# Conditioner denominators in PSUM banks, and one PSUM bank for the experts' first product

## What was changed

The denominators of the first two jobs are written by their backward scan into PSUM: the chunks of the first job into ps_gate and ps_o[1] in turn, those of the second into ps_o[1]. The numerators of the first job go to ps_up. While these jobs run, all down products use ps_o[0] alone (groups 0 to 11), and from group 12 on both banks again. Among the experts the denominators go to ps_up, so the first products of all experts use ps_gate; that product is issued last in its step, behind the second product of the expert before, the spread and the norms, and waits until VectorE has read the expert before it. One weight unit of the second quarter moves ahead of the first h tile.

```diff
--- before.py
+++ after.py
@@ -46,7 +46,8 @@
 def unit_order(steps):
 
     first = weight_units(0)
-    units = first[:10] + [("y", 0, 0), first[10], ("y", 0, 1), first[11], ("y", 0, 2), ("y", 0, 3)]
+    ahead = [w for q in range(1, 4) for w in weight_units(q)]
+    units = first[:10] + [("y", 0, 0), first[10], ("y", 0, 1), first[11], ("y", 0, 2), ("y", 0, 3)] + ahead[:1]
     begins, homes = [], []
     for n, (b, q, i) in enumerate(steps):
         for nb in range(1, 4):
@@ -58,7 +59,8 @@
         homes.append(len(units))
         units.append(("h", b, q, i))
         if b == 0 and q < 3:
-            units += weight_units(q + 1)[3 * i:3 * i + 3]
+            at = 1 + 12 * q + 3 * i
+            units += ahead[at:at + 3]
     return units, begins, homes
 
 
@@ -133,6 +135,7 @@
     UNITS, BEGINS, HOMES = unit_order(STEPS)
     NU = len(UNITS)
     LASTS = BEGINS[-1]
+    SHARED = 12
     COND = conditioner_steps(BEGINS)
     COND_AT = [min(u for u, (k, _) in COND["f"].items() if k == j) for j in range(6)]
     LATE = late_conditioner_steps()
@@ -253,6 +256,22 @@
             if KC <= j < KC * (NB + 2):
                 return ek[c % 2], fT[:, :], eu, ekv[:, :]
             return late_e[:, c % 2, 0, :], late_f[:, c % 2, 0, :], late_e[:, c % 2, 1, :], late_f[:, c % 2, 1, :]
+
+        def denominator_of(j, c):
+
+            if j < KC:
+                return (ps_gate, ps_o[1])[c % 2][:, :]
+            if j < KC * 2:
+                return ps_o[1][:, :]
+            if j >= KC * (NB + 2):
+                return ps_up[:, :]
+            return chunk_buffers(j, c)[0]
+
+        def numerator_of(j, c):
+
+            if j < KC:
+                return ps_up[:, :], ps_up[:, :]
+            return chunk_buffers(j, c)[3], num[:, :]
 
         def split_home(part, a):
             k = part % 4
@@ -400,6 +419,10 @@
                 return yT[:, :, :, P * unit[2]:P * unit[2] + P].rearrange("p a k t -> p (a k) t")
             return hT[N_OF[unit] % 4].rearrange("p a k t -> p (a k) t")
 
+        def sums_of(k):
+
+            return ps_o[(k + 1) % 2 if k >= SHARED else 0][:, :]
+
         def constant_of(u):
 
             return ps_o[2][:, :]
@@ -679,7 +702,7 @@
                 act.wait_ge(s_cd, j * NCD + 4)
                 if j:
                     act.wait_ge(s_ce, j * NCE)
-                inverse_of(j, chunk_buffers(j, c)[0])
+                inverse_of(j, denominator_of(j, c))
 
             def cond_ini(layer, j, c, b, which):
 
@@ -940,7 +963,7 @@
 
             def cond_a2(layer, j, c, b):
                 at = j * NCD
-                e, _, _, ekv_ = chunk_buffers(j, c)
+                ekv_ = chunk_buffers(j, c)[3]
                 dd = decay(layer, j, c, b)
                 dve.wait_ge(s_pu, j * NPU + 1)
                 v.tensor_tensor_scan(fwd_n[:, :], dd, ekv_, 0.0, ALU.mult, ALU.add).then_inc(s_cd, 1)
@@ -949,23 +972,29 @@
                     v.tensor_tensor(ini[:, 0:1], fwd_n[:, T - 1:T], gb[:, layer, c, b:b + 1], ALU.mult).then_inc(s_ini, 1)
                 dve.wait_ge(s_ini, j * 2 + 1)
                 dve.wait_ge(s_cd, at + 1)
-                v.tensor_tensor_scan(e[:, ::-1], dd, fwd_d[:, ::-1], ini[:, 1:2], ALU.mult, ALU.add).then_inc(s_cd, 1)
+                if j >= KC:
+                    dve.wait_ge(s_ce, j * NCE)
+                elif j >= 2:
+                    dve.wait_ge(s_ce, (j - 1) * NCE)
+                v.tensor_tensor_scan(denominator_of(j, c)[:, ::-1], dd, fwd_d[:, ::-1], ini[:, 1:2], ALU.mult, ALU.add).then_inc(s_cd, 1)
 
             def cond_a3(layer, j, c, b):
                 at = j * NCD
-                e, f_, eu_, ekv_ = chunk_buffers(j, c)
+                _, f_, eu_, _ = chunk_buffers(j, c)
+                den = denominator_of(j, c)
+                back, num_ = numerator_of(j, c)
                 dd = decay(layer, j, c, b)
                 k = kb[:, layer, c, b:b + 1]
                 dve.wait_ge(s_cd, at + 3)
-                v.scalar_tensor_tensor(out=e, in0=e, scalar=k, in1=eu_,
+                v.scalar_tensor_tensor(out=den, in0=den, scalar=k, in1=eu_,
                                        op0=ALU.mult, op1=ALU.add).then_inc(s_cd, 1)
                 dve.wait_ge(s_ini, j * 2 + 2)
-                v.tensor_tensor_scan(ekv_[:, ::-1], dd, fwd_n[:, ::-1], ini[:, 0:1], ALU.mult, ALU.add).then_inc(s_cd, 1)
-                dve.wait_ge(s_pu, j * NPU + 2)
                 if j:
                     dve.wait_ge(s_ce, j * NCE)
+                v.tensor_tensor_scan(back[:, ::-1], dd, fwd_n[:, ::-1], ini[:, 0:1], ALU.mult, ALU.add).then_inc(s_cd, 1)
+                dve.wait_ge(s_pu, j * NPU + 2)
                 dve.wait_ge(s_cd, at + 5)
-                v.scalar_tensor_tensor(out=num[:, :], in0=ekv_, scalar=k, in1=f_,
+                v.scalar_tensor_tensor(out=num_, in0=back, scalar=k, in1=f_,
                                        op0=ALU.mult, op1=ALU.add).then_inc(s_cd, 1)
 
             def cond_min(j, c):
@@ -978,7 +1007,7 @@
 
             def quotient(layer, j, c, b, y_free, at):
 
-                e = chunk_buffers(j, c)[0]
+                e = denominator_of(j, c)
                 dve.wait_ge(s_rd, j + 1)
                 v.scalar_tensor_tensor(out=e, in0=e, scalar=1e-8, in1=rd[:, :],
                                        op0=ALU.max, op1=ALU.mult).then_inc(s_ce, 1)
@@ -995,7 +1024,8 @@
             def cond_b(j, c, b, y_free):
                 dve.wait_ge(s_th, j + 1)
                 dve.wait_ge(s_cd, j * NCD + 6)
-                v.scalar_tensor_tensor(out=num[:, :], in0=th[:, c % 2, :], scalar=1.0, in1=num[:, :],
+                num_ = numerator_of(j, c)[1]
+                v.scalar_tensor_tensor(out=num[:, :], in0=th[:, c % 2, :], scalar=1.0, in1=num_,
                                        op0=ALU.add, op1=ALU.mult).then_inc(s_ce, 1)
                 quotient(0, j, c, b, y_free, j * NCE + 2).then_inc(s_ce, 1)
 
@@ -1063,7 +1093,7 @@
                 b, i, _, n = GROUPS[k]
                 dve.wait_ge(s_down, n + 1)
                 dve.wait_ge(s_xres[i], 16 * b + 16)
-                v.scalar_tensor_tensor(out=x_res[:, i, :], in0=ps_o[k % 2][:, :], scalar=2.0 ** -(KH + KW),
+                v.scalar_tensor_tensor(out=x_res[:, i, :], in0=sums_of(k), scalar=2.0 ** -(KH + KW),
                                        in1=x_res[:, i, :], op0=ALU.mult, op1=ALU.add).then_inc(s_x1, 1)
 
             def split_low(part):
@@ -1129,7 +1159,6 @@
                 did(v.tensor_tensor(cm, cm, mx[:, :].unsqueeze(2).to_broadcast(over_e),
                                     ALU.mult))
 
-            ps_e = (ps_gate, ps_up)
 
             def expert(b, e):
 
@@ -1137,7 +1166,7 @@
                 dve.wait_ge(s_cbs, b * NE + (e + 1))
                 if e >= 4 or not (isinstance(b, int) and b == 0):
                     dve.wait_ge(s_mlo, b * NE + (e - 3))
-                v.scalar_tensor_tensor(out=ms[:, e % 4, :], in0=ps_e[e % 2][:, :], scalar=2.0 ** -KM,
+                v.scalar_tensor_tensor(out=ms[:, e % 4, :], in0=ps_gate[:, :], scalar=2.0 ** -KM,
                                        in1=cbs[:, e % 2, :], op0=ALU.mult, op1=ALU.mult).then_inc(s_m, 1)
 
             def finish(b):
@@ -1315,9 +1344,11 @@
                 landed(("h", b, q, i))
                 if b == 0 and i == 0:
                     pe.wait_ge(s_tw_lo, W_OF[2, q, 3] + 1)
-                if g == GROUPS[k][2] and k >= 2:
-                    pe.wait_ge(s_x1, k - 1)
-                split_product(ps_o[k % 2][:, :], lambda a, n: hT[g % 4][:, a, n, :], lambda c, n: wd[:, q, c, n, :],
+                if g == GROUPS[k][2] and k >= 1:
+                    pe.wait_ge(s_x1, k - 1 if k >= SHARED else k)
+                if k == SHARED:
+                    pe.wait_ge(s_ce, 2 * KC * NCE)
+                split_product(sums_of(k), lambda a, n: hT[g % 4][:, a, n, :], lambda c, n: wd[:, q, c, n, :],
                               4, g == GROUPS[k][2], g == GROUPS[k][3], s_down)
 
             def weight_parts(u):
@@ -1370,11 +1400,11 @@
                 ins.then_inc(s_cb, 1)
 
             def first(b, e):
-                if e < 2 and isinstance(b, int) and b == 0:
-                    pe.wait_ge(s_silu if e == 0 else s_h, 16 * NB)
+                if b or e:
+                    pe.wait_ge(s_m, b * NE + e)
                 else:
-                    pe.wait_ge(s_m, b * NE + (e - 1))
-                split_product(ps_e[e % 2][:, :], lambda a, k: wa[:, a, k, RANK * e:RANK * e + RANK],
+                    pe.wait_ge(s_silu, 16 * NB)
+                split_product(ps_gate[:, :], lambda a, k: wa[:, a, k, RANK * e:RANK * e + RANK],
                               lambda c, k: turned_y(b)[:, c, k, :], KC, True, True, s_e1)
 
             def second(b, e, tiles=range(NT)):
@@ -1411,24 +1441,21 @@
                     cond_x((NB + b + 1) * KC + c, c, ps_m)
                 if following and e == AT_LOGITS:
                     logits(b + 1)
-                if 1 < after < NB * NE:
-                    if after % NE == 0:
```

(15 more changed lines are left out.)

## What the kernel has to compute

```python
def bi_wkv(r, k, v, w, u, time_emb):              # the conditioner: r = x, k = v = side input
    tf = sigmoid(sum(time_emb, -1))
    decay = exp(-exp(w)) * (0.5 + 0.5 * tf)
    ek = exp(minimum(k, 30.0));  ekv = ek * v
    nf, df = forward scan of (ekv, ek):  a = a * decay + in
    nb, db = the same scan run backward
    euk = exp(minimum(u + k, 30.0))
    num = nf + nb - ekv + euk * v
    den = df + db - ek + euk
    return sigmoid(r) * (num / maximum(den, 1e-08)) * (0.8 + 0.2 * tf)

def ffn0(y):                                       # layer 0; dq: quantise and dequantise fp8, blocks of 32
    h = silu(dq(y) @ dq(gate_w).T) * (dq(y) @ dq(up_w).T)
    return dq(h) @ dq(down_w).T

def ffn1(y):                                       # layer 1
    w = softmax((y / norm(y)) @ router_w);  combine = top 2 of 8, renormalised
    return sum over e of combine[:, e] * (y @ Wa[e] @ Wb[e])

x = x + ffn0(bi_wkv(x, side, side, w0, u0, cond))
x = x + ffn1(bi_wkv(x, side, side, w1, u1, cond))
```

## The kernel as it stood

| what | value |
|---|---|
| measured time, median of 3 | 1008.34 us (1007.86 to 1008.77) |
| the profiled execution | 1008.49 us, span 1006.8 us |
| busy: TensorE, VectorE, ScalarE, GpSimd | 83%, 79%, 56%, 55% |
| chain that ended last | PE 51%, DVE 20%, ACT 11%, issue 9%, POOL 5%, DMA 3% |

### Its profile

How to read it: one execution, slowest core, us unless ns; L and a number is a source line. 1 busy time by engine, 2 the same in 40 slices (tenths; PEclk the granted TensorE clock), 3 DMA queues, 4 the chain that set the end, 5 groups by cost and what they waited for, 6 DMA issues and landing times.

```text
span 1006.8 us, 11862 instructions
## 1 busy us (share of the span) xinstructions
PE 834.1 (83%) x3920; PEld 417.6 (41%) x3920; DVE 798.9 (79%) x1251; ACT 567.9 (56%) x869; POOL 553.9 (55%) x467
## 2 busy tenths in 40 slices
PE   2224687877787999999999999999878968978998
PEld 1112343433343444444444444454334634634554
DVE  6997599898989998899888898877946798696221
ACT  6655546557577665666656676556526437535321
POOL 3445676757676666566566676563634624641421
PEclk9999989879899999999999999999989788788999
DMA  6121322314141262222422242222742002001011
GB/s 209 32 94 32 85 62 74 77 49 85 42 136 22 63 177 52 56 63 63 126 63 63 63 95 53 53 43 63 198 112 87 26 17 84 1 0 43 1 42 42
DMA packets 113453, 69.22 MB, mean 69 GB/s; under 512 B 89072, under 2 KB 93168, under 8 KB 112752
## 3 DMA queue, kind: packets, MB, share of 16 engines
q1 hardware_dynamic: 107616, 63.22, 24.7%
q10 hardware_dynamic: 5776, 5.24, 1.7%
HBM read 39.08 MB, written 8.39 MB: 47 GB/s over the span
## 4 chain that ended last, share of the span: by engine, by line
PE 51%; DVE 20%; ACT 11%; issue 9%; POOL 5%; DMA 3%; SPq 0%; DVEq 0%; ACTq 0%; POOLq 0%
PE ps_up L1245 15%; PE ps_gate L1245 14%; PE ps_o L1245 10%; PE ps_o L1389 5%; DVE ps_o L1047 2%; DVE qp L1023 2%; POOL qp L555 2%; PE ps_m L1351 2%; POOL qp L561 2%; DVE fwd_d L936 2%; DMA f_nat<-in_fside_BxSxS_dram 1%; DVE src L1036 1%; PE ps_t L1252 1%; ACT L860 1%; POOL split L566 1%
## 5 line engine op out<-in xcount | busy, mean ns | idle before, releaser
L561 POOL TENSOR_TENSOR qp<-qp,scale 128x512 f32<-128x512 f32 x128 | 134.1, 1047 | 187.9 <-DVE qp L1029 187.6
L555 POOL TENSOR_TENSOR qp<-src,rinv 128x512 f32<-128x512 f32 x128 | 152.5, 1191 | 89.2 <-DVE rinv L1060 87.2
L1245 PE MATMUL ps_gate<-wg,yT 128*128 128x512 f16 x768 | 189.5, 400 | 5.2 <-ACT silu L723 3.2
L1245 PE MATMUL ps_up<-wu,yT 128*128 128x512 f16 x768 | 177.6, 381 | 8.0 <-DVE src L1036 8.0
L1245 PE MATMUL ps_o<-wd,hx 128*128 128x512 f16 x768 | 178.8, 383 | 5.0 <-DMA hx<-split 4.9
L715 ACT ACTIVATE ps_o<-qp 128x512 f32<-128x512 f32 x128 | 76.8, 600 | 112.4 <-DVE qp L1029 111.8
L1245 PEld LDWEIGHTS ps_gate<-wg,yT 128*128 128x128 f16 x768 | 78.4, 103 | 99.1 <-issue 19.0
L1245 PEld LDWEIGHTS ps_up<-wu,yT 128*128 128x128 f16 x768 | 74.9, 98 | 98.1 <-DVE src L1036 11.5
L1245 PEld LDWEIGHTS ps_o<-wd,hx 128*128 128x128 f16 x768 | 75.5, 99 | 95.1 <-DMA hx<-split 6.9
L566 POOL TENSOR_TENSOR split<-qp,split 128x512 f16<-128x512 f32 x80 | 101.7, 1271 | 8.6 <-ACT split L708 8.5
L1047 DVE TENSOR_REDUCE ps_o<-src 128x16 f32<-128x512 f32 x128 | 88.3, 690 | 17.1 <-ACT src L730 12.0
(11 more groups left out here) (205 smaller groups left out, 1416.2 us busy)
## 6 DMA issues: line engine op xcount, KB each, us to landing
f_nat<-in_fside_BxSxS_dram SPq DMA_DIRECT2D x6, 1024.0 KB, 6.2
src<-in_L_ffn_gate_w_dram SPq DMA_DIRECT2D x16, 256.0 KB, 2.6
x_nat<-in_x_dram SPq DMA_DIRECT2D x4, 1024.0 KB, 8.2
x_res<-in_x_dram SPq DMA_DIRECT2D x16, 256.0 KB, 2.7
src<-in_L_ffn_up_w_dram SPq DMA_DIRECT2D x16, 256.0 KB, 2.7
src<-in_L_ffn_down_w_dram SPq DMA_DIRECT2D x16, 256.0 KB, 3.1
x_dram<-x_res SPq DMA_DIRECT2D x16, 256.0 KB, 2.8
x_nat<-x_dram SPq DMA_DIRECT2D x3, 1024.0 KB, 5.3
```

The source lines that it names most:

```text
L555: nc.gpsimd.tensor_tensor(blocks(qp[:, u % 4, :]), blocks(src[:, u % 4, :]), spread(rinv[:, u % 4, :]), ALU.mult).then_inc(s_qp, 1)
L561: nc.gpsimd.tensor_tensor(at, at, spread(scale[:, u % 4, :]), ALU.mult).then_inc(s_deq, 1)
L1245: ins = t.matmul(bank_, lhs(a, k), rhs(c, k), start=first and k == 0 and n == 0, stop=last and k == nk - 1 and n == 2)
```

## A guess before measuring

The prediction saw no single limit: TensorE nearly gapless in the middle, VectorE and its hand-overs with ScalarE setting the pace at both ends. Its terms, 16 + 2.5 + 7 - 5 = 20 us, gave 988 us, between 975 and 1000 us.

## Timing with the edit

The edit saved 3.7% of the run time.

The kernel after takes 972.24 us (970.91 to 972.93) against 1008.56 us for the kernel before in the same rounds: a ratio of 0.9625, 95% interval 0.9586 to 0.9664, or 36 us less. The predicted time was 988 us, with 975 to 1000 us as the range, so the direction was right and the gain nearly twice the forecast.

What follows compares the result with a forecast made beforehand.

Steps and rivals of the forecast that it cites:

- What an operation saves: Quotient operations with the denominator in PSUM: each falls from 1.12 to 1.47 us to 0.69 us, 20 us over 12 jobs.
- How much of it is on the path: VectorE was taken to be on the path for perhaps two thirds of the 25 us saved: 16 us.
- The weight unit: Ahead of the first hidden tile, where VectorE waits 7.3 us, one more weight unit fills about 2.5 us.
- The order: Among the experts, the chain from router's logits to ScalarE's table load gets some 2.5 us shorter, three times: 7 us.
- One bank, held until VectorE has read it: Among the experts, the next first product waits for VectorE's read and can lie open between two experts: 5 us lost.
- The strongest way to the other side: The 4.1 us product lies open in full in eight steps, 33 us against 25 us gained: 1016 us; slower had chance 0.05.

## Afterwards

### Why the prediction was too small, point by point

The main causes of the 36 us are two. The first is the denominators in PSUM, which freed VectorE from waiting for GpSimd's accesses to SBUF: the second of the three operations that form a quotient took 1.64 us beside a GpSimd product before and 0.70 us beside one after. With the early denominators and numerators put back in SBUF alone the kernel took 983.0 us, 10.8 us more than the kernel after; with the last denominators put back alone it took 981.0 us, 8.8 us more (13.5 us among the experts in a profile of its slowest run). The second is TensorE's new order among the experts: with two banks and the last denominators in SBUF, but the new order, the kernel took 979.8 us, and its profile is 11.3 us shorter among the experts than that of the kernel before. The moved weight unit adds 4.2 us in the step that it leaves and 8 us by the medians (980.4 us with it put back alone). One bank in place of two gives 1 to 6 us back. In the profiles these parts, to the end of the span, sum to 34.9 us of the 35.6 us gained, with the moments of lower clock in them: 8.4 (early), 8.1 (unit), 13.5 (last) and 11.3 (order), less 6.4 (one bank).

- **What an operation saves: right.** The prediction took 1.12 to 1.47 us down to 0.69 us for the quotient operations. They measure 0.70, 0.70 and 0.75 us. (Its 12 "jobs" are the 12 chunks of three jobs; the sum of 20 us is right.) It expected 25 us less work for VectorE in all, and VectorE was busy 21.5 us less. In the kernel before, the slow ones lie under a GpSimd operation (1.62 us against 0.69 us alone).
- **How much of it is on the path: the first step that failed.** VectorE was taken to be on the path for two thirds of the 25 us, 16 us, and the two thirds had no row behind them. With the early buffers back in SBUF the first turned tile of y comes 8.1 us later for 8.3 us more of VectorE's work: all of it. Among the experts seven of the eight quotient steps take 1.4 to 1.8 us longer with the denominators in SBUF, against 1.68 us by the rows: again nearly all of it. Together they were worth some 22 us in the profiles (10.1 us up to h tile 56 and 11.9 us in the quotient steps) and 20 us by the medians, so the discount was the step that failed. Only the second job fell short (1.3 us up to h tile 8 and 2.0 us up to h tile 56); why is not shown.
- **The weight unit: the second step that failed.** It was priced at 2.5 us, the part of VectorE's gap that VectorE's own work would fill. It is to be priced where it was taken out: from h tile 11 to 12 the time fell from 16.3 us to 11.6 us, and in front it cost nothing. With the unit put back alone the kernel took 980.4 us (974.09 to 982.0), and in its profile that step took 15.8 us, 4.2 us more, and the stage up to h tile 56 was 6.5 us longer. Of these, 3.0 us arose in one step at a granted clock of 0.87 against 1.00, so how much beyond 4.2 us is the unit's own stays open.
- **The order: mechanism right, size too small.** The prediction took the 4.1 us product out of the chain ahead of ScalarE's table load and set 2.5 us for each of three logits steps, 7 us. Those steps measured 4.0, 5.7 and 3.6 us shorter with the new order and two banks, about the whole product and not a part of it. In the second of them the logits products ahead also ran faster, 3.71 us against 6.97 us, at a higher granted clock. To the end of the kernel the order was worth 11.3 us in place of 7 us; a part of it came with a mean granted clock of 0.94 among the experts against 0.90 before.
- **One bank, held until VectorE has read it: the sum took 5 us off, and the runs show 1 to 6 us.** With the last denominators in SBUF, the kernel took 981.0 us with one bank and 979.8 us with two, and the two profiles lie 6.4 us apart, 4.8 us of it in steps with a lower granted clock. The step had the right sign; its size is not settled.
- **The strongest way to the other side** supposed that with one bank the product lies open between two experts, for 1016 us. It does not in this change, and the reason is the position of the product: issued last, it waited 1.6 us in total. Issued first as before, with the same one bank, it waited 56.9 us and the kernel took 1029.5 us, slower than the kernel before. The loss is larger than the 33 us set for it: the spread and the second product stand in TensorE's program behind the waiting product, and TensorE comes back at a lower clock: in 16 of the 32 experts the first product's matrix products took 476 ns each against 386 ns after, with a mean granted clock among the experts of 0.87 against 0.94.

In the kernel before, a first product of 4.06 us stood between the 32 logits products and the second product. In the kernel after, the same step reads as follows in TensorE's timeline:

```profile
762.55 4.20 PE L1381 MATMUL ps_m<-rw,y_two 128*128 128x9 f32 x32
766.60 5.28 PE L1419 MATMUL ps_o<-wu,wd 128*128 128x512 f16 x12
771.67 0.89 PE L1399 MATMUL ps_t<-ident,cmb 128*128 128x128 f32 x4
772.40 2.75 PE L1274 MATMUL ps_gate<-wd,wg 128*128 128x512 f16 x12
```

The spread (L1399) now comes after one product instead of two, and the first product runs while ScalarE copies the spread and loads its table.

### What to carry to other kernels

When VectorE shares a stage with GpSimd, look for operations of one shape that have two durations, and see whether GpSimd runs beside the long ones: here one operand moved to a free PSUM bank brought the short duration (0.70 against 1.64 us), and where VectorE was in the chain nearly all of it counted. The bank given up for this was cheap (1 to 6 us) with the product that needs it issued last, behind everything that others wait for, and cost more than the whole gain (1029.5 against 972.2 us) with it issued first. Price a moved piece of work at the place it leaves, by what a step of that stage takes, and not only by the gap that it fills. And before a difference of a few us is read from one profile, compare its time with those of the kernel's other runs, and the granted clocks.

### What the runs showed of the hardware

TensorE's clock fell while it was busy without a gap. The windows of the kernel after around the first logits (length, PE, PEld, DVE, ACT and POOL busy, granted clock, DMA share, GB/s):

```profile
762.50:766.60 4.10, 4.10 (x35) 4.10 (x33) 4.03 (x5) 3.49 (x5) 2.59 (x1) 0.86 0.02 4
766.60:771.70 5.10, 5.10 (x14) 1.87 (x15) 4.99 (x5) 1.11 (x2) 4.78 (x3) 0.50 0.00 0
771.70:777.00 5.30, 5.30 (x27) 2.81 (x26) 1.23 (x3) 4.34 (x6) 2.59 (x3) 0.95 0.00 0
```

The fall came while TensorE ran 32 products of only 9 columns, busy all the time; the 12 wide products behind them ran at 0.50, the lower of its two levels (1.2 GHz), and took 5.1 us instead of 2.6 us. The same happens at the logits in the middle of the kernel: the step from h tile 57 to 58, which holds them, took 11.26 us in the kernel before, 12.94 us in the kernel after and 14.59 us in two of the experiments, with no edit there that explains it. Such moments probably are most of the spread between runs of one kernel: with the unit put back, the four runs had 974.09 us at a mean clock of 0.964, 979.75 us at 0.958, 981.04 us at 0.954 and 982.0 us at 0.953. They are also why the price of one bank stays open.
